# Tanh for two exponentials, five shared units behind the loop, and sums of results on TensorE

## The diff under test

Both powers become a tanh on ScalarE (a sigmoid is half of one plus tanh of half the argument), so GpSimd has none of the four `ratio` operations between its dispatches. Silu's tanh stands in ScalarE's queue ahead of the issue of the constants' load. The last group of shared units is split: 27 units ahead of the loop and 5 behind it. TensorE sums the pieces of results from the second on, not from the fifth on. A token's number is now counted so that a partition's results lie in one run in DRAM, and the blocks of the last shared job join x2 ahead of the second piece.

```diff
-JOBS = [(g, UNITS_G * g, UNITS_G * (g + 1)) for g in range(NG)]
+BEHIND = 5
+JOBS = ([(g, UNITS_G * g, UNITS_G * (g + 1)) for g in range(NG - 1)]
+        + [(NG - 1, UNITS_G * (NG - 1), UNITS - BEHIND), (NG - 1, UNITS - BEHIND, UNITS)])
...
-DVE_SUMS = 4
+DVE_SUMS = 1
...
-        sumY = [psV, psT2, psG]
+        sumY = [psV, psT2, psG, psA, psU1]
...
-            bv = back_dram.rearrange("(i p k) d -> p i k d", p=P, k=TOPK)
+            bv = back_dram.rearrange("(p i k) d -> p i k d", p=P, k=TOPK)
...
-            pool.wait_ge(s_first, 16)
-            step(g.tensor_scalar(silu[:], fst[:, FIRST["cT"]], -1.0, 1.0, ALU.mult, ALU.mult))
-            g.tensor_tensor(silu[:], euler[:, 0:BATCH], silu[:], ALU.pow).then_inc(silu_exp, 1)
...
-            def ratio(q):
-                i4 = slice(QT * q, QT * q + QT)
-                pool.wait_ge(dif_done, q + 1)
-                g.tensor_tensor(wgt[:, 1, i4], euler[:, i4], wgt[:, 0, i4], ALU.pow).then_inc(dif_exp, 1)
...
-            ratio(1)
             dispatch(0, range(SENT_AT[max(SENT_AT)][1], TOPK * QT))
-            dispatch(1, range(2))
-            ratio(2)
-            dispatch(1, range(2, TOPK * QT))
-            ratio(3)
-            for q in range(2, PARTS):
+            for q in range(1, PARTS):
                 dispatch(q, range(TOPK * QT))
...
             act.dma_start(par[:], params).then_inc(s_par, 16)
+            act.wait_ge(s_first, 16)
+            s.activation(tanhc[:], fst[:, FIRST["cT"]], ACT.Tanh, scale=0.5).then_inc(tanhc_done, 1)
             act.dma_start(cst[:], consts).then_inc(s_cst, 16)
...
+            def ratio(q):
+                i4 = slice(QT * q, QT * q + QT)
+                act.wait_ge(dif_done, q + 1)
+                s.activation(wgt[:, 1, i4], wgt[:, 0, i4], ACT.Tanh, scale=0.5).then_inc(tanh_done, 1)
...
+                if n in (6, 8, 10):
+                    ratio((n - 6) // 2)
             for u in range(FRONT_UNITS, BEFORE):
                 gelu(u)
+                if u == FRONT_UNITS:
+                    ratio(PARTS - 1)
...
-                dve.wait_ge(silu_exp, 1)
-                step(ts(silu[:], silu[:], 1.0, None, ALU.add))
-                step(v.reciprocal(silu[:], silu[:]))
-                tt(scT[:], silu[:], fst[:, FIRST["cT"]], ALU.mult).then_inc(silu_done, 1)
+                dve.wait_ge(tanhc_done, 1)
+                stt(scT[:], tanhc[:], 1.0, halfc[:], ALU.add, ALU.mult).then_inc(silu_done, 1)
...
-                dve.wait_ge(dif_exp, q + 1)
-                step(ts(wgt[:, 0, i4], wgt[:, 1, i4], 1.0, None, ALU.add))
-                step(v.reciprocal(first, wgt[:, 0, i4]))
-                tt(second, first, wgt[:, 1, i4], ALU.mult).then_inc(wgt_done, 1)
+                dve.wait_ge(tanh_done, q + 1)
+                ts(second, wgt[:, 1, i4], -0.5, 0.5, ALU.mult, ALU.add)
+                ts(first, wgt[:, 1, i4], 0.5, 0.5, ALU.mult, ALU.add).then_inc(wgt_done, 1)
...
+            shared_base(0)
+            shared_base(1)
             bias_halves()
-            shared_base(0)
-            for u in range(UNITS_G + BACK_LAG, BEFORE + 2):
-                if (j := job_behind(u, BACK_LAG)) is not None:
-                    shared_base(j)
...
             take_first(0, 0, experts_from(0)[1])
+            for j in range(2, len(JOBS) - 2):
+                shared_base(j)
...
+                if n == 1:
+                    shared_base(len(JOBS) - 1)
                 if start == GT * (NG - 1):
-                    shared_base(len(JOBS) - 1)
                     dve.wait_ge(base_done, len(JOBS))
...
-    number = TOPK * (P * np.arange(NT)[None, :, None] + np.arange(P)[:, None, None]) + np.arange(TOPK)
+    number = TOPK * (np.arange(NT)[None, :, None] + NT * np.arange(P)[:, None, None]) + np.arange(TOPK)
```

More of the change, by code:

```diff
@@ L58 @@
 MIN_GATE = 0.25
-EULER = float(np.e)
 SKIP = 1000000
@@ L113, in program @@
         empty, unscale16 = sb("empty", [P, ROW], I32), sb("unscale16", [P, P], F16)
-        euler, half_pow = sb("euler", [P, NT]), sb("half_pow", [P, 2 + NT])
+        half_pow = sb("half_pow", [P, 2 + NT])
         x_sb, x2 = sb("x_sb", [P, NT, D]), sb("x2", [P, NT, D])
@@ L120, in program @@
         sb2 = sb("sb2", [P, 1])
-        silu, scT = sb("silu", [P, BATCH]), sb("scT", [P, BATCH])
+        halfc, tanhc, scT = sb("halfc", [P, BATCH]), sb("tanhc", [P, BATCH]), sb("scT", [P, BATCH])
         ssm, nsin = sb("ssm", [P, 24]), sb("nsin", [P, 1])
@@ L181, in program @@
         const_done, cast_done = sem("const_done"), sem("cast_done")
-        silu_exp, silu_done, mods_done, mod_copied, mod8_done, ca_done = (
-            sem(n) for n in ("silu_exp", "silu_done", "mods_done", "mod_copied", "mod8_done", "ca_done"))
+        tanhc_done, silu_done, mods_done, mod_copied, mod8_done, ca_done = (
+            sem(n) for n in ("tanhc_done", "silu_done", "mods_done", "mod_copied", "mod8_done", "ca_done"))
         m2_done, mod_pow = sem("m2_done"), sem("mod_pow")
@@ L200, in program @@
         s_dup = [sem(f"s_dup{q}") for q in range(PARTS)]
-        dif_done, dif_exp, wgt_done = sem("dif_done"), sem("dif_exp"), sem("wgt_done")
+        dif_done, tanh_done, wgt_done = sem("dif_done"), sem("tanh_done"), sem("wgt_done")
         s_sent, s_zero = sem("s_sent"), sem("s_zero")
@@ L348, in _ @@
             g = nc.gpsimd
-            g.memset(euler[:], EULER)
             g.memset(half_pow[:, 0:1], 0.5)
             step(g.memset(half_pow[:, 1:], -0.5))
-            pool.wait_ge(s_first, 16)
-            step(g.tensor_scalar(silu[:], fst[:, FIRST["cT"]], -1.0, 1.0, ALU.mult, ALU.mult))
-            g.tensor_tensor(silu[:], euler[:, 0:BATCH], silu[:], ALU.pow).then_inc(silu_exp, 1)
             pool.wait_ge(m2_done, 1)
@@ L424, in _ @@
             for n in range(BATCH + 3):
-                if n == 7:
-                    ratio(0)
                 if 0 <= n - 2 < BATCH:
@@ L657, in _ @@
             ts(nbim, bim, -1.0, None, ALU.mult)
+            step(ts(halfc[:], fst[:, FIRST["cT"]], 0.5, None, ALU.mult))
             def stat(i):
@@ L859, in weigh @@
                 i4 = slice(QT * q, QT * q + QT)
-                tt(wgt[:, 0, i4], top[:, i4, 1], top[:, i4, 0], ALU.subtract).then_inc(dif_done, 1)
+                tt(wgt[:, 0, i4], top[:, i4, 0], top[:, i4, 1], ALU.subtract).then_inc(dif_done, 1)
             def weights(q):
```

## The computation

```python
mod = (_silu(c) @ wmod).reshape(8, 6, 1, -1)          # silu of 8 x 128 values
h = _layernorm(x) * (1 + ca) + sa
x = x + ga * ssm(h)                                   # 8 x 256 tokens of 128
h = _layernorm(x) * (1 + cb) + sb
sh = _gelu(einsum('td,sdh->sth', h, sW1) + sb1)       # 2 shared experts, hidden 512
shared = (einsum('sth,shd->std', sh, sW2) + sb2).mean(axis=0)
gates = h @ rW + rb
topk_vals, topk_idx = top_k(gates, 2)
topk_probs = softmax(topk_vals)                       # two weights for each token
moe = sum over the token's two experts of prob * (gelu(h @ W1[e] + b1[e]) @ W2[e] + b2[e])
x = x + gb * (shared + moe)
```

## The kernel as it stood

| What | Value |
|---|---|
| time, median of 3 runs | 202.13 us (199.74 to 202.81) |
| profiled execution | 199.62 us, span 197.8 us |
| TensorE busy | 156.1 us, 79% |
| VectorE busy | 134.7 us, 68% |
| GpSimd busy | 120.4 us, 61% |
| ScalarE busy | 114.4 us, 58% |
| chain that ended last | TensorE 37%, VectorE 24%, GpSimd 17%, issue 10%, DMA 9% |

### Profiler output for the unedited kernel

How to read it: one execution, slowest core, us unless ns; L and a number is a source line. 1 busy time by engine, 2 the same in 40 slices (tenths; PEclk the granted TensorE clock), 3 DMA queues, 4 the chain that set the end, 5 groups by cost and what they waited for, 6 DMA issues and landing times.

```text
span 197.8 us, 5158 instructions
## 1 busy us (share of the span) xinstructions
PE 156.1 (79%) x1373; PEld 121.1 (61%) x1373; DVE 134.7 (68%) x592; ACT 114.4 (58%) x304; POOL 120.4 (61%) x165
## 2 busy tenths in 40 slices
PE   0540766655859899999619999999999999989970
PEld 0420645645535436444219999999999999964440
DVE  2999999999773585984008768757767667610675
ACT  2155265762745656464204888888878878855410
POOL 3625379775788878887710477877778777771000
PEclk9999999997979999999975999999999999999999
DMA  5945892010122231133121222222222222000973
GB/s 185 341 163 173 301 399 82 28 33 27 40 70 67 67 99 40 40 94 109 46 60 48 65 79 68 67 75 73 74 72 61 70 67 56 27 21 9 306 232 92
DMA packets 22408, 19.91 MB, mean 101 GB/s; under 512 B 3038, under 2 KB 18666, under 8 KB 22394
## 3 DMA queue, kind: packets, MB, share of 16 engines
q1 hardware_dynamic: 19680, 14.75, 24.3%
q0 software_dynamic: 2272, 4.24, 6.9%
q10 hardware_dynamic: 442, 0.76, 1.2%
HBM read 12.80 MB, written 6.34 MB: 97 GB/s over the span
## 4 chain that ended last, share of the span: by engine, by line
PE 37%; DVE 24%; POOL 17%; issue 10%; DMA 9%; SPq 1%; POOLq 0%; ACT 0%; DVEq 0%
POOL expert_rows L411 15%; PE psY L1216 10%; PE psG L1216 9%; DMA w_raw<-expert_results 3%; PE psU L1203 2%; PE psU L1202 2%; PE psU L1201 2%; DVE gs L784 2%; DVE xh L793 2%; DVE gs L776 2%; DMA expert_results<-results,to_row 2%; POOL wgt L403 2%; DVE stats L661 2%; DMA fst<-in_first 1%; PE psT L1187 1%
## 5 line engine op out<-in xcount | busy, mean ns | idle before, releaser
L463 POOL DMA_INDIRECT expert_results<-results,to_row x39 | 38.8, 996 | 21.2 <-issue 9.8
L411 POOL DMA_INDIRECT expert_rows<-rows,pos x32 | 33.8, 1057 | 9.9 <-issue 8.9
L532 ACT ACTIVATE hs<-psU,par 128x512 f32<-128x512 f32 x32 | 22.0, 688 | 19.3 <-PE psU L1097 19.3
L597 ACT ACTIVATE hs<-psU,b_now 128x128 f32<-128x128 f32 x80 | 22.8, 368 | 13.4 <-PE psU L1203 10.7
L963 DVE COPY gs<-w1hl 128x1024 f16 x39 | 17.4, 446 | 10.2 <-issue 10.2
L1216 PE MATMUL psY<-gd,hs 128*128 128x128 f32 x160 | 22.2, 282 | 0.0
L1216 PE MATMUL psG<-gd,hs 128*128 128x128 f32 x152 | 21.1, 282 | 0.0
L1216 PEld LDWEIGHTS psY<-gd,hs 128*128 128x128 f32 x160 | 19.4, 192 | 0.0
L1216 PEld LDWEIGHTS psG<-gd,hs 128*128 128x128 f32 x152 | 18.5, 192 | 0.0
L1039 PE MATMUL psV<-h1T,par 128*128 128x256 f32 x16 | 6.9, 523 | 13.7 <-DVE psU L764 13.0
L955 DVE COPY xgT<-psT 128x256 f16<-128x256 f16 x20 | 5.8, 291 | 16.3 <-PE psT L1187 15.8
(11 more groups left out here) (228 smaller groups left out, 463.9 us busy)
## 6 DMA issues: line engine op xcount, KB each, us to landing
w_raw<-in_w SPq DMA_DIRECT2D x20, 256.0 KB, 6.0
xg<-expert_rows SPq DMA_DIRECT2D x39, 65.0 KB, 1.8
x_sb<-in_x SPq DMA_DIRECT2D x4, 256.0 KB, 5.4
mtab<-modulation SPq DMA_DIRECT2D x8, 128.0 KB, 3.5
rows<-rows SPq DMA_DIRECT2D x8, 128.0 KB, 2.2
w_raw<-expert_results SPq DMA_DIRECT2D x4, 256.0 KB, 6.8
w_raw<-expert_results SPq DMA_DIRECT2D x2, 512.0 KB, 5.2
expert_results<-results,to_row POOLq DMA_INDIRECT x39, 2.3
```

Of the source, the lines that this page charges most:

```text
L411: g.indirect_dma_start(rows_dram, bass.IndirectOffsetOnAxis(ap=pos[:, n:n + 1], axis=0), rows[:, n // TOPK, n % TOPK, :], None).then_inc(s ...
L463: g.indirect_dma_start(back_dram, bass.IndirectOffsetOnAxis(ap=to_row[:, n:n + 1], axis=0), yg[:, n, :], None, bounds_check=T * TOPK - 1, ...
L532: s.activation(hs[:, u % 4, :], hidden_of(u)[:], ACT.Gelu, bias=p_("b1")[:, r:r + 1], scale=1.0 / WSCALE).then_inc(act_done, 1)
L597: last = s.activation(hs[:, n, ch * P:ch * P + P], routedU[n][:, ch * P:ch * P + P], ACT.Gelu, bias=b1_now[:, n, ch:ch + 1], scale=1.0 / W ...
```

## A guess before measuring

Up to the loop the chain of waits was taken to run through GpSimd's dispatches, behind it through TensorE's units and sums, then VectorE. Gains of 2.5 + 2.7 = 5.2 us from 202.1 gave 196.9 us, range 193.8 to 199.6.

## On the chip

The edit saved 1.2% of the run time.

The changed kernel takes 199.07 us in the median of 20 runs (196.21 to 202.17), the kernel before, run beside it, 202.12 us (198.47 to 203.37). The ratio is 0.988, with a 95% interval from 0.984 to 0.992: 1.2% or about 2.4 us faster, where 5.2 us were forecast. The profiled execution took 197.01 us, with a span of 195.2 us (before 197.8). The ratio compares only executions within 1.5% of the fastest of their own kernel, so it lies nearer to 1 than the two medians do.

What follows compares the result with a forecast made beforehand.

Steps and rivals of the forecast that it cites:

- three powers give 2.9 us, the first rows come near 100.0 us: GpSimd's dispatches: three pow operations between them, about 0.95 us each, go; first rows near 100.0 us, not 103.3.
- "0.4 us" for the shorter conditioning: Ahead of the loop: the shorter conditioning gives 0.4 us towards the sooner first rows.
- TensorE can't use all of that: Loop's start: three more units of 1.51 us ahead keep TensorE until about 101.5 us, then ScalarE's 0.69 us copy follows.
- the loop's pace comes about 2.5 us earlier: Loop's start: sooner rows, quicker products and a sooner shared block bring the steady pace 2.5 us forward; 1.79 us a tile stays.
- the sums start near 186 us, cost 6 us, and VectorE ends 2.7 us sooner: Behind the loop: five units, not eight; TensorE's five sums from 186 us cost 6; VectorE ends near 192.9, not 195.6.
- The way not to gain that I had named: Late constants delay first turns, TensorE's extra units delay the loop, sums wait for reads: 202 us or slightly above; no separate chance.

## Review

### Why the prediction was wrong

The direction was right and the size was not: 5.2 us less were forecast, about 2.4 us were measured (ratio 0.988, interval 0.984 to 0.992). In the profiled executions, with spans of 197.8 and 195.2 us, 1.5 us of the gain lie ahead of the loop and 1.1 us behind it, where 2.5 and 2.7 were forecast.

**The main cause of the gain ahead of the loop is the tanh, and of that behind it, as far as single executions can show it, the split of the shared units.** With the split alone (27 units ahead of the loop and 5 behind it) the loop reached its pace at 108.63 us, like the kernel before (108.68), and with the whole change at 107.18 us. With the tanh alone it took 1.8 us less from GpSimd's last step ahead of the dispatches to the pace, with the split alone 0.3 us less and with both 1.4. So the front's 1.5 us are the powers' removal, but for some 0.3 us of clock. The tail shrank from 19.66 to 18.28 us with the split alone and to 18.53 with everything. Two kernels without the split had 18.93 and 18.74 us, so 0.5 to 1.4 us are the split's. By time each part alone was as good as the whole (199.47 us for the tanh, 199.22 for the split, 199.07 for both), but four executions of each part can't separate that, where executions of one kernel lie up to 6 us apart.

**Step "three powers give 2.9 us, the first rows come near 100.0 us": right in what the powers cost, missed on where the dispatch starts.** The dispatches took 44.6 us instead of 47.6, but the first came 1.8 us later, at 53.74 us. GpSimd stood idle for 2.82 us (before 0.99) while a DMA queue refilled its instructions. With fewer instructions ahead, that refill had slid from about 44 us to between 51 and 52 us, right before the first dispatch. Four memsets without use at the start put it back to 44 us, and the idle time fell to 0.34 us: the refill held the dispatch by 2.5 us. The rows came at 102.2 us and not at 100.0. The "0.4 us" for the shorter conditioning was oversized too: VectorE's last step of it started at 6.08 us instead of 6.14, behind other small operations in its queue, and the scan stage began at 18.84 us instead of 18.91.

**Step "TensorE can't use all of that": right.** I had its units end at about 101.5 us; they ended at 101.83. When the four memsets brought the first dispatch 2.3 us forward in the changed kernel, the last one ended 1.2 us sooner and the loop's pace came only 0.35 us sooner, as TensorE took up the rows at 101.77 us and VectorE, with a shared block before it, at 102.50. So of the front's missing 1.0 us the late dispatch is 0.35. With the tanh and the memsets, but with only 24 units ahead of the loop, the pace began at 104.14 us. Some 2 us of that lead are dispatches that were done sooner (95.3 against 97.2 us), and some 0.6 us are the work that TensorE and VectorE have ahead of the rows.

**Step "the loop's pace comes about 2.5 us earlier": failed.** TensorE was to be free at 101.5 us where the rows had come at 103.3; that is 1.8 us, so the high clock and the last shared block had to give the other 0.7. They gave 0.26 us beside what the sooner rows brought, and the first rows came 1.24 us sooner and not 1.8. The clock did stay high: the products of the first layer came 0.05 us apart, not 0.11. By the Trainium skill, page "TensorE: Matmul & The Clock Gate", section "What's actually happening", an idle TensorE is set back to half its clock; the trace agrees, with 0.59 granted from 104 to 109 us before and 1.00 after. But the start isn't made of these products. From VectorE's first copy of rows to the first second-layer products it took 4.96 us before and 4.70 with the clock high: 0.26 us. (With the tanh alone the granted clock was 0.50 from 104 to 109 us, and it took 5.40 us; the clock can cost 0.7 us here.) In between VectorE works through the last shared block (1.4 us) ahead of the third tile's weights and rows, as before, because its place in the queue didn't change. No run moved it, so what it costs there is not shown. The block came sooner only by as much as the rows did (103.72 to 102.48 us, 1.24 us); 1.24 + 0.26 = 1.5 us.

**Step "the sums start near 186 us, cost 6 us, and VectorE ends 2.7 us sooner": failed, and is the 1.6 us missing behind.** Three fewer units did end TensorE's work in time, but then it waited for data. The second piece landed at 185.4 us, 11.0 us behind the last tile's result, where I had taken 10.1: from the piece's issue at 180.43 us it took 4.94 us, and the long runs did not help it: with short ones it took at most 4.1 us in one execution and 4.45 in another. The five sums took 6.3 us and not 6, and VectorE ended 1.25 us behind them and not 0.9: 0.9, 0.3 and 0.35 us make the 1.6. And the sums' price to VectorE was misjudged: it waited 2.0 us for them, as much as it saved. With four of the six pieces summed by VectorE again, it took 10.21 us from the first piece to the end, against 9.93 us, and 0.41 us of that was a wait for a product at the low clock. What the tail did gain is mostly the shared block's 1.4 us of work, which now falls ahead of the second piece, where VectorE would wait. From the first sum to the end it took 11.14, 10.74 and 10.67 us in three kernels with the block late, 10.18 with the block early and nothing else changed in the tail, and 9.93 and 9.53 with TensorE's sums and the long runs. The last step of 0.25 to 0.65 us is little more than executions of one code differ by (0.4 to 0.5 us). With TensorE's sums and short runs it took 10.83 us, so in that execution TensorE's sums gained nothing.

The way not to gain that I had named, that constants issued behind the tanh's wait would delay the first turns, did not come: ScalarE read them at 10.29 us and the first turn started at 10.53.

### What to carry to other kernels

When work is moved from behind a wait to ahead of it, ask which engine's work ends last there once all the other edits have taken hold: three units of TensorE cost nothing while the dispatch was late, but of the 1.2 us by which it was then brought forward the loop gained only 0.35. A transfer of summing from one engine to another pays only if the receiver has its data early enough; the last engine in the row just waits otherwise. Where an engine stands idle with no releaser, look at the instruction queues in the same microseconds: a few instructions more or fewer, far ahead, moved that stall here. And before a part of a microsecond is put down to an edit, look at what the same code took in another execution: an unchanged tail differed by 0.9 us.

### What the runs showed of the hardware

- With VectorE's sums TensorE idled 4.28 us in the tail, and its two products of 256 columns then took 1.06 us instead of 0.59.
